# Cross-attention with the scores after the last key unit and one wide transpose for the last key; self-attention with four tiles weighed together

## The chip, the cores and the metric

The kernel runs on one core of a Trainium2 chip. A core has TensorE (PE, matrix products, with a weight load PEld beside it), VectorE (DVE), ScalarE (ACT), GpSimd (POOL), SyncE (SP, which issues transfers here) and 16 DMA engines. The metric is the device time of one launch in microseconds (us); the median of the runs is compared.

## The reference

One layer of a Perceiver on 64 sequences of 32 rows and 512 columns, each with 257 context rows of 256 columns:

```python
x = x + cross_attention(layernorm(x), ctx)   # 16 heads of 128
x = x + self_attention(layernorm(x))         # 16 heads of 32, over the 32 rows of a sequence
x = x + experts(layernorm(x))                # 8 experts, the best 2 per row
# cross_attention
q = rmsnorm((x @ Wq) per head) * gq;  k = rmsnorm((ctx @ Wk) per head) * gk;  v = ctx @ Wv
out = softmax(q @ k.T / sqrt(128)) @ v @ Wo
```

All of it is float32. The kernel splits each factor of a product into a high and a low part (hi, lo) and adds three products (`three_products`, L21 to L23).

## The kernel before, in words

The stages follow one another: queries (0 to 344 us), attend (344 to about 1670), project_values (to 1950), self_attend (to 2216), project_and_route (to 2300), experts (to 2587). The change touches attend and self_attend alone. Each engine has its own program, written by hand; semaphores join them. Nothing reorders: an engine runs its instructions in the order of its program.

**attend** takes the 64 sequences one by one (a "batch" here), in a loop by pairs (`by_pairs`). The queries have been multiplied with Wk in the stage before, so scores are products of the context with those (24 matmuls of 258 columns, `one` of PE). The norm of the keys still needs the keys themselves: eight "key units" of six matmuls each (`keys`, L723), whose results ACT squares (L801) and DVE sums by head (L868); POOL takes the roots (L998, L1002: k_rstd). In one turn PE makes batch b's attention and the keys of b + 1, in this order: scores of b; two transposes of the factors k_rstd (L720); key unit 0; four "spread" matmuls (L750) that lay a head's factor over its 32 rows, from 48 partitions (hi parts in 16, lo parts in 16 from 32 on); key units 1 to 4; eight transposes of the probabilities (L761); four transposes of the last column (L765); key units 5 to 7; the products with the context rows (14 matmuls, L777 for the 257th row). DVE scales the scores and takes each row's top (L890, a product that keeps a maximum), negates it (L893, minus_top), ACT takes the exponential (L830), DVE divides (L936, probs) and splits the transposed probabilities (L941). The context has 257 rows, two tiles of 128 and one row over: this row and its probabilities are kept as three parts on 65 partitions (row_parts, prob_parts), made anew in each batch (L841, L899, L901, L944). POOL makes the low parts of the query scores, of the transposed context and of the context rows (q_lo, ctx_t_lo, rows_lo). `within(i, k)` says if a batch exists.

**self_attend** takes 16 tiles of 128 rows (four sequences each), two at a time in eight blocks. In a block PE transposes the next block's normalised x, makes the scores of a tile (L1413, 32 records), and between these the six units of matmuls of the next block's queries, keys and values. `weigh` (L1419) multiplies the values of one tile with its probabilities for 8 heads at a time, twice per tile, after the first and the second unit; the probabilities lie in `own`, a mask of 128 x 128 per head that holds four blocks of 32 and zeros. Its 32 output rows go to one quarter of the partitions (`quadrant`). ACT copies them out (`regroup`, L1510); ACT and DVE place the probabilities in the mask (L1497, L1617).

Of the kernel before, what the change touches and what calls it, by code (L numbers as in the profile page):

```python
# [11 lines left out]
P = 128  # L12
# [484 lines left out]
def attend(nc, ctx_t, ctx_rows, ctx_last, last_t, wk, scores_scratch, values_scratch, wv, wv_hl, u_in, room,  # L497
# [20 lines left out]
    LAST = 2 * Q + 1  # L518
# [8 lines left out]
    with ExitStack() as stack:  # L527
# [8 lines left out]
        row_in = [mem.sbuf(f"row_in{i}", [LAST, C]) for i in range(2)]  # L536
        rows_hl = mem.pair("rows", [P, ST, C])
        row_parts = mem.sbuf("row_parts", [LAST, C], F32R)
# [18 lines left out]
        prob_parts = mem.sbuf("prob_parts", [LAST, H * Q], F32R)  # L557
        places = places_in(room)
        out_sb = [places(CC * H * Q).rearrange("p (c n) -> p c n", c=CC) for i in range(2)]
        spare = mem.sbuf("spare", [P, 1])  # L560
        zeros = mem.sbuf("zeros", [Q + H, L])
        spread_f32 = mem.sbuf("spread_f32", [Q + H, HG, P])
        spread = mem.sbuf("spread", [Q + H, HG, P], F32R)
        turned_parts = mem.sbuf("turned_parts", [Q + H, L], F32R)
        spare2 = mem.sbuf("spare2", [P, 1])
        ps_scores = mem.banks("ps_scores", HG)
# [17 lines left out]
        row_lo = mem.sem("row_lo")  # L584
# [6 lines left out]
        keys_root = mem.sem("keys_root")  # L591
        spread_filled = mem.sem("spread_filled")
        spread_made = mem.sem("spread_made")
        turned = mem.sem("turned")
# [5 lines left out]
        factor_out = mem.sem("factor_out")  # L600
        factor_last = mem.sem("factor_last")
# [36 lines left out]
        with nc.Block() as block:  # L638
            @block.sync
            def _(sp):  # L640
# [5 lines left out]
                def load_rows(i, k):  # L646
                    if within(i, k - 2):
                        sp.wait_ge(rows_lo, 2 * i + k - 1)
                        sp.wait_ge(row_lo, 2 * i + k - 1)
# [3 lines left out]
                    sp.dma_start(row_in[k % 2][0:LAST:Q, :],  # L653
                                 ctx_last[b].to_broadcast([3, C])).then_inc(rows_loaded[k % 2], 16)
# [21 lines left out]
                sp.wait_ge(padded, 3)  # L676
                load_rows(0, 0)
                load_q(0, 1)
                load_ctx_t(0, 2)

# [26 lines left out]
            def _(pe):  # L707
# [9 lines left out]
                def turn_factors(count, tiles):  # L717
                    pe.wait_ge(keys_root, ST * count + 1)
                    for t, factors in enumerate(tiles):
                        done = pe.transpose(ps_turn[1][0:H, t * P:(t + 1) * P], factors, ident[:, :])  # L720
                    done.then_inc(turned, 1)
# [13 lines left out]
                def one(i, k):  # L735
                    pe.wait_ge(q_lo, 2 * i + k + 1)
                    for g in range(HG):
                        for c in range(CC):
                            done = three_products(
                                pe, ps_scores[g][:, 0:SP2], [w[:, c, g * P:(g + 1) * P] for w in q_hl],  # L740
                                [w[:, c, :] for w in ctx_t_hl[k % 2]], c == 0, c == CC - 1)
                        done.then_inc(scores_ready, 1)
                    if within(i, k - 1):
                        pe.wait_ge(out_copied, CC * (2 * i + k))
# [9 lines left out]
                    if within(i, k + 1):  # L754
                        keys(i, k + 1, range(1, 5))
                    pe.wait_ge(factor_out, 2 * (2 * i + k) + 2)
                    for t in range(ST):
                        for g in range(HG):
                            if t == 0:
                                pe.wait_ge(probs_ready, HG * (2 * i + k) + g + 1)  # L760
# [9 lines left out]
                    pe.wait_ge(probs_lo, 3 * (2 * i + k) + 3)  # L770
                    pe.wait_ge(rows_lo, 2 * i + k + 1)
                    pe.wait_ge(row_lo, 2 * i + k + 1)
                    for c in range(CC):
# [3 lines left out]
                        pe.matmul(ps_turn[c][:, :], row_parts[:, c * P:(c + 1) * P], prob_parts[:, :],  # L777
# [7 lines left out]
                turn_factors(0, [last_rstd[:, :]])  # L785
# [6 lines left out]
                pe.wait_ge(last_kept, 1)  # L792
                by_pairs(pe, one, 1)

            @block.scalar
            def _(act):
# [12 lines left out]
                def turned_high(count, width):  # L809
                    act.wait_ge(turned, count + 1)  # L810
                    act.activation(turned_parts[0:H, 0:width], ps_turn[1][0:H, 0:width],  # L811
                                   ACT.Copy).then_inc(turned_hi, 1)

                def one(i, k):
                    turned_high(2 * i + k + 1, L)
                    squares(i, k + 1, range(0, 1))
                    if within(i, k - 1):
                        act.wait_ge(scores_scaled, HG * (2 * i + k))
                    for j in range(2):
                        act.wait_ge(factor_turned, 2 * (2 * i + k) + j + 1)  # L820
# [4 lines left out]
                    if within(i, k - 1):  # L825
                        act.wait_ge(probs_turned, 3 * (2 * i + k))
                    for g in range(HG):
                        if g % 2 == 0:
                            act.wait_ge(top_ready, 2 * (2 * i + k) + g // 2 + 1)
                        act.activation(probs[:, g, :], scaled[:, g, :], ACT.Exp, bias=minus_top[:, g:g + 1],  # L830
                                       accum_out=total[:, g:g + 1]).then_inc(exp_ready, 1)
                        if g == 1:
# [1732 lines left out]
```

## Time and profile before

| | us |
|---|---|
| median of 3 runs (lowest, highest) | 2587.54 (2587.24, 2588.82) |
| the profiled execution, its span | 2588.24, 2586.5 |
| attend, batch loop, PE busy | 1273.77 of 1281 |
| self-attention, blocks, PE busy | 215.56 of 231 |
| whole span: PE, DVE, ACT, POOL busy | 2435.8, 1599.5, 1203.0, 1077.3 |

The span is what the profiler saw of the device's work, a little shorter than the time that the run is given. A line of a timeline gives the start of an instruction in us from the span's start, how long it took, its engine, its line in the kernel, what it writes and reads, its shape, and in brackets how long the engine had been idle before it and what ended that. Matmuls overlap one another: a row's duration is longer than the step to the next row, so steps are read from starts. "x8" joins eight alike.

### The profile page before, as it was taken

What the parts mean: (1) busy time and instruction counts of PE and PEld (TensorE: products, weight loads), DVE (VectorE), ACT (ScalarE), POOL (GpSimd) and SP (SyncE); (2) the same over time, 40 slices, a digit from 0 to 9 for tenths busy, and PEclk for the clock granted to TensorE, in tenths of its full rate; (3) what the DMA queues carried; (4) which work ended last, traced back from release to release, by engine and by line L of the source; (5) the groups of instructions that cost most, each with busy time, mean ns of one, the idle gap of its engine ahead of it and who ended that gap; (6) DMA issues with size and microseconds to landing.
All of it is one profiled execution on the core that took longest, in us unless ns stands there. A gap on an engine that the chain in (4) does not pass through costs nothing. (4 is left out here: it accounts for less than half of the span.)

```text
span 2586.5 us, 43851 instructions
## 1 busy us (share of the span) xinstructions
PE 2435.8 (94%) x14003; PEld 2060.7 (80%) x14003; DVE 1599.5 (62%) x3764; ACT 1203.0 (47%) x2314; POOL 1077.3 (42%) x926
## 2 busy tenths in 40 slices
PE   7999969999999999999999999799998999768997
PEld 5888858888888888888888888688887888557896
DVE  6555546666666666666666666654445565575774
ACT  4333325555555555555555555543332444314664
POOL 3444435555555555555555555300000000023775
PEclk9999989999999999999999999899998999877998
DMA  4343342222222222222222222475541000453665
GB/s 154 115 122 117 110 148 70 77 73 73 84 86 73 73 73 92 79 73 73 82 89 73 73 73 91 124 200 146 137 107 49 1 1 1 159 187 66 114 115 82
DMA packets 211267, 241.74 MB, mean 93 GB/s; under 512 B 10560, under 2 KB 161280, under 8 KB 209920
## 3 DMA queue, kind: packets, MB, share of 16 engines
q1 hardware_dynamic: 200896, 216.73, 26.7%
q0 software_dynamic: 10304, 24.12, 5.4%
q8 instruction: 41, 0.67, 0.1%
q14 instruction: 26, 0.21, 0.0%
HBM read 152.74 MB, written 88.08 MB: 93 GB/s over the span
## 5 line engine op out<-in xcount | busy, mean ns | idle before, releaser
L801 ACT ACTIVATE a_k_sq<-a_ps_keys 128x512 f32<-128x512 f32 x516 | 306.2, 593 | 326.9 <-PE a_ps_keys L23 221.2
L21 PE MATMUL a_ps_keys<-a_wk_hi,a_ctx_t_hi 128*128 128x512 f32 x1024 | 422.6, 413 | 3.8 <-ACT a_k_sq L801 3.8
L23 PE MATMUL a_ps_keys<-a_wk_hi,a_ctx_t_lo 128*128 128x512 f32 x1024 | 405.0, 395 | 0.0
L22 PE MATMUL a_ps_keys<-a_wk_lo,a_ctx_t_hi 128*128 128x512 f32 x1024 | 404.2, 395 | 0.0
L868 DVE TENSOR_REDUCE a_k_ms<-a_k_sq 128x4 f32<-128x512 f32 x512 | 344.1, 682 | 80.2 <-ACT a_k_sq L801 61.0
L1002 POOL TENSOR_TENSOR a_k_rstd<-a_k_var,all_minus_half 128x16 f32<-128x16 f32 x128 | 372.7, 2912 | 14.5 <-PE a_ps_turn L720 4.1
L21 PEld LDWEIGHTS a_ps_keys<-a_wk_hi,a_ctx_t_hi 128*128 128x128 f32 x1024 | 192.9, 188 | 51.0 <-issue 4.1
L23 PEld LDWEIGHTS a_ps_keys<-a_wk_hi,a_ctx_t_lo 128*128 128x128 f32 x1024 | 192.9, 188 | 46.2
L22 PEld LDWEIGHTS a_ps_keys<-a_wk_lo,a_ctx_t_hi 128*128 128x128 f32 x1024 | 193.9, 189 | 37.0
L982 POOL TENSOR_TENSOR a_q_lo<-a_q_in,a_q_hi 128x1024 fp32r<-128x1024 f32 x64 | 160.7, 2511 | 117.5 <-DVE a_q_hi L906 117.5
L998 POOL TENSOR_TENSOR a_k_var<-a_k_ms,all_eps 128x16 f32<-128x16 f32 x128 | 27.5, 215 | 415.0 <-DVE a_k_ms L868 415.0
L1655 POOL TENSOR_TENSOR s_x_var<-s_moments,all_eps 128x2 f32<-128x2 f32 x8 | 1.6, 196 | 477.1 <-DVE s_moments L1554 477.1
L21 PE MATMUL a_ps_scores<-a_ctx_t_hi,a_q_hi 128*128 128x258 f32 x512 | 146.6, 286 | 0.7 <-ACT a_last_factor L861 0.7
L23 PE MATMUL a_ps_scores<-a_ctx_t_hi,a_q_lo 128*128 128x258 f32 x512 | 145.5, 284 | 0.0
L22 PE MATMUL a_ps_scores<-a_ctx_t_lo,a_q_hi 128*128 128x258 f32 x512 | 145.5, 284 | 0.0
L850 ACT ACTIVATE kept_x_res<-a_ps_turn 128x512 f32<-128x512 f32 x128 | 76.6, 599 | 131.7 <-PE a_ps_turn L777 131.7
L426 DVE CUSTOM_DVE_ANT_0 q_q_sq<-q_q_sb 128x128 f32<-128x128 f32 x256 | 66.3, 313 | 104.2 <-ACT q_q_sb L351 104.2
L482 POOL TENSOR_TENSOR q_q_rstd<-q_q_var,all_minus_half 128x4 f32<-128x4 f32 x64 | 65.6, 1026 | 155.6 <-DVE q_q_var L426 155.6
L830 ACT ACTIVATE a_probs<-a_scaled,a_minus_top 128x257 f32<-128x257 f32 x256 | 127.9, 502 | 0.8 <-DVE a_minus_top L893 0.8
L914 DVE TENSOR_TENSOR a_turned_parts<-a_ps_turn,a_turned_parts 16x256 fp32r<-16x256 f32 (+1 forms) x65 | 26.8, 413 | 156.7 <-ACT a_turned_parts L811 156.6
L2461 POOL DMA_INDIRECT out_x<-e_rows_room,e_added_to x46 | 93.7, 2037 | 63.6 <-ACT e_rows_room L2349 52.6
L351 ACT ACTIVATE q_q_sb<-q_ps_q 128x512 f32<-128x512 f32 x64 | 38.2, 598 | 156.9 <-PE q_ps_q L23 156.9
(301 smaller groups left out, 6838.4 us busy)
## 6 DMA issues: line engine op xcount, KB each, us to landing
scores_scratch<-q_staged SPq DMA_DIRECT2D x64, 512.0 KB, 4.1
a_q_in<-scores_scratch SPq DMA_DIRECT2D x64, 512.0 KB, 4.1
values_scratch<-kept_x_res SPq DMA_DIRECT2D x64, 512.0 KB, 2.9
ahead_u_in<-values_scratch SPq DMA_DIRECT2D x64, 512.0 KB, 5.2
a_ctx_t_in<-in_ctx_t SPq DMA_DIRECT2D x64, 258.0 KB, 4.2
a_rows_in<-in_ctx_rows SPq DMA_DIRECT2D x64, 256.0 KB
all_raw<-in_experts SPq DMA_DIRECT2D x8, 1473.5 KB, 7.0
q_x_in<-in_x SPq DMA_DIRECT2D x8, 512.0 KB, 5.6
```

The source lines that it names most:

```text
L21: pe.matmul(out, left_hi, right_hi, start=first, stop=False)
L22: pe.matmul(out, left_hi, right_lo, start=False, stop=False)
L23: return pe.matmul(out, left_lo, right_hi, start=False, stop=last)
L426: done = dve.tensor_tensor_reduce(q_sq[:, t, h, :], q_sb[:, n % 2, t, h, :], q_sb[:, n % 2, t, h, :], 1.0 / D, EPS, ALU.mult, ALU.add, q_v ...
L482: pool.tensor_tensor(q_rstd[:, n % 2, t, :], q_var[:, n % 2, t, :], minus_half[:, 0:4], ALU.pow).then_inc(q_root, 1)
L801: act.activation(k_sq[place][:, :], ps_keys[place][:, :], ACT.Square, scale=float(P) ** -0.5).then_inc(keys_squared, 1)
L830: act.activation(probs[:, g, :], scaled[:, g, :], ACT.Exp, bias=minus_top[:, g:g + 1], accum_out=total[:, g:g + 1]).then_inc(exp_ready, 1)
L850: act.activation(out_sb[k % 2][:, c, :], ps_turn[c][:, :], ACT.Copy).then_inc(out_copied, 1)
L868: dve.tensor_reduce(out, k_sq[place][:, :].rearrange("p (h d) -> p h d", h=4), AX_X, ALU.add).then_inc(keys_summed, 1)
L982: pool.tensor_tensor(q_hl[1][:, :, :], q_in[k % 2][:, :, :], q_hl[0][:, :, :].bitcast(F32), ALU.subtract).then_inc(q_lo, 1)
L1002: pool.tensor_tensor(k_rstd[:, t, :], k_var[:, t, :], minus_half[:, 0:1].to_broadcast([P, H]), ALU.pow).then_inc(keys_root, 1)
L2461: pool.indirect_dma_start(out=out[:, :], out_offset=bass.IndirectOffsetOnAxis(ap=routing.added_to[:, at:at + 1], axis=0), in_=y_sb[j % 2][ ...
```

## The change

In attend, the 257th row and its probabilities are put on all 128 partitions. The row parts are no longer made in each batch: all 64 last rows are split once at the start, written to a new DRAM tensor last_parts and read from there, three small transfers per batch. The last column of the probabilities is copied 32 times over by DVE (last_wide), PE transposes it in one 128 x 128 transpose into the first bank of the keys, ACT and DVE make its parts from there (last_signed, place_last). The spread matmuls and turned_parts are as wide as the partitions, zeros where there is nothing. The factors are transposed into spare columns of the scores' banks, so that ps_turn is not needed for them. Key units 1 to 6 run ahead of the probability transposes (FIRST = 7), unit 7 behind them, and the next batch's scores behind that and ahead of the products with the context rows. The negated top is made for one column at a time. ACT's copy of the second half of the output moves into the next turn. rows_high moves behind sums, rows_low behind q_low and ctx_t_low.

In self_attend, four tiles (two blocks) are weighed together in four quarters of four heads, each quarter 16 matmuls whose outputs go round the four quadrants of the partitions; this comes in every second block and once at the end. There are four masks and four value buffers, the loops are written out, POOL places quadrants 2 and 3, ACT copies a quarter out for 128 partitions, and the weights' staging buffers lie in the last two masks, which are cleared after them.

The diff, cut to its core:

```diff
 attend, PE
-                    turn_factors(2 * i + k + 1, [k_rstd[:, t, :] for t in range(ST)])
+                    turn_factors(i, k)
                     if within(i, k + 1):
                         keys(i, k + 1, range(0, 1))
-                    pe.wait_ge(turned_lo, 2 * i + k + 2)
+                    if within(i, k - 1):
+                        pe.wait_ge(out_copied, CC * b)
+                    pe.wait_ge(turned_lo, b + 2)
...
-                        keys(i, k + 1, range(1, 5))
+                        keys(i, k + 1, range(1, FIRST))
...
-                    for g in range(HG):
-                        done = pe.transpose(ps_scores[0][0:LAST, g * P:(g + 1) * P],
-                                            probs[:, g, L:S].to_broadcast([P, LAST]), ident[:, :])
-                    done.then_inc(probs_turned, 1)
+                    pe.wait_ge(last_widened, b + 1)
                     if within(i, k + 1):
-                        keys(i, k + 1, range(5, UNITS))
+                        pe.wait_ge(keys_squared, unit(i, k + 1, (FIRST - 1) // 2 * 2 + 1))
+                    pe.transpose(ps_keys[0][:, 0:P], last_wide[:, :],
+                                 ident[:, :]).then_inc(last_prob_turned, 1)
+                    if within(i, k + 1):
+                        keys(i, k + 1, range(FIRST, UNITS))
+                        scores(i, k + 1)
...
 attend, DVE
-                    dve.tensor_scalar(minus_top[:, 2 * j:2 * j + 2], top[:, 2 * j:2 * j + 2], -1.0, None,
-                                      ALU.mult).then_inc(top_ready, 1)
+                    for g in (2 * j, 2 * j + 1):
+                        dve.tensor_scalar(minus_top[:, g:g + 1], top[:, g:g + 1], -1.0, None,
+                                          ALU.mult).then_inc(top_ready, 1)
...
+                    dve.tensor_copy(last_wide[:, :].rearrange("p (g q) -> p g q", g=HG),
+                                    probs[:, :, L:S].to_broadcast([P, HG, Q])).then_inc(last_widened, 1)
+                    sums(i, k + 1, range(4, FIRST))
...
+                    place_last(i, k)
+                    sums(i, k + 1, range(FIRST, UNITS))
 attend, POOL
-                    rows_low(i, k)
                     if within(i, k + 1):
                         q_low(i, k + 1)
                     if within(i, k + 2):
                         ctx_t_low(i, k + 2)
+                    rows_low(i, k)
 attend, SP
+                    for r in range(ROLES):
+                        sp.dma_start(row_parts[k % 2][r:P:Q, :].bitcast(F32),
+                                     last_parts[b, r:r + 1, :].to_broadcast([HG, C])).then_inc(row_parts_in[k % 2], 16)
 self_attend, PE
-                    for h in range(half * H // 2, (half + 1) * H // 2):
-                        done = pe.matmul(ps_o[quadrant((T * k + t) % 4), h // 4 % 2, h % 4 * P:(h % 4 + 1) * P],
-                                         v_sb[k % 2][:, t, h * D:(h + 1) * D], own[t][:, h, :],
-                                         start=True, stop=True)
+                    for h in range(4):
+                        head = 4 * quarter + h
+                        for i in range(TOGETHER):
+                            v = v_sb[(T * group + i // T) % 4]
+                            done = pe.matmul(ps_o[quarter % 2][quadrant(i), h * P:(h + 1) * P],
+                                             v[:, i % T, head * D:(head + 1) * D], own[i][:, head, :],
+                                             start=True, stop=True)
...
+                            if group is not None and t == 0 and u < 2:
+                                weigh(group, 2 * u)
+                                weigh(group, 2 * u + 1)
+                for quarter in range(QUARTERS):
+                    weigh(GROUPS - 1, quarter)
 self_attend, POOL
+                pool.wait_ge(w_lo, PIECES)
+                for o in own[2:]:
+                    pool.memset(o[:, :, :], 0.0).then_inc(own_zeroed, 1)
```

What moves on the engines, where they wait or are waited for. PE in attend, at the probability transposes, before (a_ps_keys are key units, a_ps_turn the transposed probabilities):

```order
L23 MATMUL a_ps_keys<-a_wk_hi,a_ctx_t_lo 128x512
L761 MATMUL a_ps_turn<-all_ident,a_probs 128x128 x8
L765 MATMUL a_ps_scores<-all_ident,a_probs 65x128 x4
L21 MATMUL a_ps_keys<-a_wk_hi,a_ctx_t_hi 128x512
L22 MATMUL a_ps_keys<-a_wk_lo,a_ctx_t_hi 128x512
L23 MATMUL a_ps_keys<-a_wk_hi,a_ctx_t_lo 128x512
```

and now:

```order
L23 MATMUL a_ps_keys<-a_wk_hi,a_ctx_t_lo 128x512
L790 MATMUL a_ps_turn<-all_ident,a_probs 128x128 x8
L796 MATMUL a_ps_keys<-all_ident,a_last_wide 128x128
L21 MATMUL a_ps_keys<-a_wk_hi,a_ctx_t_hi 128x512
L22 MATMUL a_ps_keys<-a_wk_lo,a_ctx_t_hi 128x512
L23 MATMUL a_ps_keys<-a_wk_hi,a_ctx_t_lo 128x512
```

The four transposes of the last column are one, into the keys' bank, and it stands in front of the eighth key unit instead of the sixth.

PE in attend, behind the eighth key unit, before:

```order
L22 MATMUL a_ps_keys<-a_wk_lo,a_ctx_t_hi 128x512
L23 MATMUL a_ps_keys<-a_wk_hi,a_ctx_t_lo 128x512
L21 MATMUL a_ps_turn<-a_probs_hi,a_rows_hi 128x512
L22 MATMUL a_ps_turn<-a_probs_lo,a_rows_hi 128x512
L23 MATMUL a_ps_turn<-a_probs_hi,a_rows_lo 128x512
```

and now:

```order
L22 MATMUL a_ps_keys<-a_wk_lo,a_ctx_t_hi 128x512
L23 MATMUL a_ps_keys<-a_wk_hi,a_ctx_t_lo 128x512
L21 MATMUL a_ps_scores<-a_ctx_t_hi,a_q_hi 128x258
L22 MATMUL a_ps_scores<-a_ctx_t_lo,a_q_hi 128x258
L23 MATMUL a_ps_scores<-a_ctx_t_hi,a_q_lo 128x258
```

The products with the context rows (a_ps_turn) came next; now the scores of the next batch do, and the products follow these.

DVE in attend, from the end of the second pair of scaled scores to the sums behind the probabilities, before:

```order
L890 ISA a_top 128x1
L893 TENSOR_SCALAR a_minus_top<-a_top 128x2
L876 REGISTER_ALU
L868 TENSOR_REDUCE a_k_ms<-a_k_sq 128x4
L933 RECIPROCAL a_share<-a_total 128x4
L936 TENSOR_SCALAR a_probs<-a_probs,a_share 128x257 x4
L876 REGISTER_ALU
```

and now:

```order
L929 ISA a_top 128x1
L933 TENSOR_SCALAR a_minus_top<-a_top 128x1 x2
L907 TENSOR_REDUCE a_k_ms<-a_k_sq 128x4 x2
L938 CAST a_rows_hi<-a_rows_in 128x512
L907 TENSOR_REDUCE a_k_ms<-a_k_sq 128x4
L978 RECIPROCAL a_share<-a_total 128x4
L981 TENSOR_SCALAR a_probs<-a_probs,a_share 128x257 x4
L984 COPY a_last_wide<-a_probs 128x128
L907 TENSOR_REDUCE a_k_ms<-a_k_sq 128x4 x3
```

The negated tops are twice as many and half as wide; one sum and the splitting of the context rows (rows_hi) come ahead of the reciprocal, and the copy last_wide stands between the probabilities and the next sums.

PE in self_attend, at a weighing between two units of a block, before:

```order
L23 MATMUL s_ps_m<-s_x_hi,s_w_lo 128x256
L1430 MATMUL s_ps_o<-s_own,s_v_sb 32x128 x8
L21 MATMUL s_ps_m<-s_x_hi,s_w_hi 128x256
L22 MATMUL s_ps_m<-s_x_lo,s_w_hi 128x256
L23 MATMUL s_ps_m<-s_x_hi,s_w_lo 128x256
```

and now:

```order
L23 MATMUL s_ps_m<-s_x_hi,s_w_lo 128x256
L1483 MATMUL s_ps_o<-s_own,s_v_sb 32x128 x32
L21 MATMUL s_ps_m<-s_x_hi,s_w_hi 128x256
L22 MATMUL s_ps_m<-s_x_lo,s_w_hi 128x256
L23 MATMUL s_ps_m<-s_x_hi,s_w_lo 128x256
```

Eight matmuls for one tile became 32 for four tiles (two quarters); there are two such places in every second block instead of four in every block.

## Rows read from the trace of the kernel before

**Rows 1.** Busy us by stretch: PE, PEld, DVE, ACT, POOL; granted clock, DMA share.
```profile
384.00:1665.00 1281.00, 1273.77 (x6595) 1045.54 (x6596) 857.81 (x2164) 673.48 (x1531) 732.50 (x571) 1.00 0.24 79
...
1985.00:2216.00 231.00, 215.56 (x1916) 188.81 (x1915) 134.09 (x237) 106.19 (x179) 5.36 (x12) 0.98 0.00 1
```

**Rows 2.** PE in order of time, one batch: start us, us, engine, line, shape, count.
```profile
1008.52 0.28 PE L21 MATMUL a_ps_scores<-a_ctx_t_hi,a_q_hi 128*128 128x258 f32 x1
...
1011.38 0.38 PE L720 MATMUL a_ps_turn<-all_ident,a_k_rstd 128*16 128x128 f32 x2
...
1012.77 0.40 PE L23 MATMUL a_ps_keys<-a_wk_hi,a_ctx_t_lo 128*128 128x512 f32 x1
1013.09 0.74 PE L750 MATMUL a_ps_turn<-a_turned_parts,a_spread 48*128 48x256 f32 x4
1013.76 0.50 PE L21 MATMUL a_ps_keys<-a_wk_hi,a_ctx_t_hi 128*128 128x512 f32 x1
1014.10 0.39 PE L22 MATMUL a_ps_keys<-a_wk_lo,a_ctx_t_hi 128*128 128x512 f32 x1
...
1019.46 1.38 PE L761 MATMUL a_ps_turn<-all_ident,a_probs 128*128 128x128 f32 x8
1020.68 0.60 PE L765 MATMUL a_ps_scores<-all_ident,a_probs 128*65 128x128 f32 x4
1021.03 0.48 PE L21 MATMUL a_ps_keys<-a_wk_hi,a_ctx_t_hi 128*128 128x512 f32 x1
1021.35 0.39 PE L22 MATMUL a_ps_keys<-a_wk_lo,a_ctx_t_hi 128*128 128x512 f32 x1
...
1028.55 0.28 PE L21 MATMUL a_ps_scores<-a_ctx_t_hi,a_q_hi 128*128 128x258 f32 x1
```

**Rows 3.** DVE in order of time, same batch, and the next one's first row.
```profile
1015.25 0.72 DVE L893 TENSOR_SCALAR a_minus_top<-a_top 128x2 f32<-128x2 f32 x1
...
1016.24 0.08 DVE L890 DVE_READ_ACCUMULATOR2_ANT a_top<- 128x1 f32 x1
...
1016.69 0.54 DVE L893 TENSOR_SCALAR a_minus_top<-a_top 128x2 f32<-128x2 f32 x1
...
1018.88 1.14 DVE L936 TENSOR_SCALAR a_probs<-a_probs,a_share 128x257 f32<-128x257 f32 x4
...
1026.13 0.69 DVE L868 TENSOR_REDUCE a_k_ms<-a_k_sq 128x4 f32<-128x512 f32 x1 [0.71 <-ACT a_k_sq L801]
1028.85 0.43 DVE L898 CAST a_rows_hi<-a_rows_in 128x512 fp32r<-128x512 f32 x1 [2.03 <-PE a_ps_turn L777]
```

**Rows 4.** POOL in order of time, same batch.
```profile
1013.43 2.52 POOL L982 TENSOR_TENSOR a_q_lo<-a_q_in,a_q_hi 128x1024 fp32r<-128x1024 f32 x1 [1.83 <-DVE a_q_hi L906]
1015.89 1.31 POOL L987 TENSOR_TENSOR a_ctx_t_lo<-a_ctx_t_in,a_ctx_t_hi 128x516 fp32r<-128x516 f32 x1
...
1027.19 2.91 POOL L1002 TENSOR_TENSOR a_k_rstd<-a_k_var,all_minus_half 128x16 f32<-128x16 f32 x1
```

**Rows 5.** The page's costliest groups: busy us, mean ns of one, idle before.
```profile
L801 ACT ACTIVATE a_k_sq<-a_ps_keys 128x512 f32<-128x512 f32 x516 | 306.2, 593 | 326.9 <-PE a_ps_keys L23 221.2
```

**Rows 6.** PE in order of time in the self-attention, blocks 0 and 2.
```profile
1985.42 1.17 PE L1413 MATMUL s_ps_s<-s_qk_t 32*128 32x128 f32 x32
...
1995.64 1.17 PE L1413 MATMUL s_ps_s<-s_qk_t 32*128 32x128 f32 x32
...
2040.64 1.17 PE L1413 MATMUL s_ps_s<-s_qk_t 32*128 32x128 f32 x32
...
2045.18 1.94 PE L1430 MATMUL s_ps_o<-s_own,s_v_sb 128*32 128x128 f32 x16
...
2054.98 1.17 PE L1413 MATMUL s_ps_s<-s_qk_t 32*128 32x128 f32 x32
```

**Rows 7.** PE's waits in the self-attention blocks: us in total, times, longest us.
```profile
PE s_ps_o L1430 <- ACT kept_mixed L1510: 8.6, 5, 3.0
```

**Rows 8.** DVE at the start of the self-attention, in order of time.
```profile
1957.43 4.20 DVE L1562 TENSOR_SCALAR s_x_norm<-kept_x_res,s_moments,s_x_var 128x512 f32<-128x512 f32 x2 [1.09 <-POOL s_x_var L1658]
```

More of the change, by code:

```diff
@@ L715, in last_keys, with turn_factors @@
                     done.then_inc(keys_ready, 1)
[L717 to L720, printed above, removed]
+                def turn_factors(i, k):
+                    b = 2 * i + k
+                    pe.wait_ge(keys_root, ST * b + ST + 1)
+                    for t in range(ST):
+                        done = pe.transpose(ps_scores[0:H, t, SPARE:SPARE + P], k_rstd[:, t, :], ident[:, :])
                     done.then_inc(turned, 1)
@@ L1433, in weigh @@
                     done.then_inc(out_ready, 1)
-                x_transposes(0, 0)
+                x_transposes(0)
                 for u in range(UNITS):
-                    unit(0, 0, u)
-                def stage(i, k):
-                    follows = within(i, k + 1)
+                    unit(0, u)
+                for n in range(BLOCKS):
+                    follows = n + 1 < BLOCKS
+                    group = finished_group(n)
                     if follows:
-                        x_transposes(i, k + 1)
+                        x_transposes(n + 1)
@@ L1457, in _ @@
+                        for u in range(3):
+                            if follows:
+                                unit(n + 1, 3 * t + u)
+                            if group is not None and t == 0 and u < 2:
[3 more added lines that the diff above has]
+                    weigh(GROUPS - 1, quarter)
             @block.scalar
@@ L1642, in stage @@
+                        norm_apply(1)
+                    keep(0, u)
+                for n in range(BLOCKS):
+                    if n + 1 < BLOCKS:
+                        x_low(n + 1)
+                    for t in range(T):
+                        shift(n, t)
+                        keep(n + 1, 3 * t)
+                        normalise(n, t)
+                        keep(n + 1, 3 * t + 1)
                         if t == 0:
-                            norm_stats(i, k + 2)
+                            norm_stats(n + 2)
@@ L1664, in _, with place @@
-                root(0, 1)
-                by_pairs(pool, lambda i, k: root(i, k + 2))
+                        pool.wait_ge(x_root, n + 1)
+                def place(n, t):
+                    tile = T * n + t
+                    pool.wait_ge(probs_turned, tile + 1)
+                    if tile >= TOGETHER:
+                        pool.wait_ge(out_ready, QUARTERS * (tile // TOGETHER))
+                    for b in (2, 3):
+                        pool.tensor_copy(own[tile % TOGETHER][quadrant(b), :, quadrant(b)],
+                                         probs_t[quadrant(b), :, :]).then_inc(own_by_pool, 1)
+                        pool.wait_ge(own_by_pool, 2 * tile + b - 1)
@@ new lines, in _ @@
+                root(0)
+                for o in own[0:2]:
+                    pool.memset(o[:, :, :], 0.0).then_inc(own_zeroed, 1)
+                root(1)
+                pool.wait_ge(w_lo, PIECES)
+                for o in own[2:]:
+                    pool.memset(o[:, :, :], 0.0).then_inc(own_zeroed, 1)
+                pool.wait_ge(own_zeroed, TOGETHER)
+                for n in range(BLOCKS):
+                    for t in range(T):
+                        place(n, t)
+                        if t == 0:
+                            root(n + 2)
```

520 lines of the change are left out of this document (259 added, 261 removed).

## The prediction

> **What bounds the kernel now.** I read the table of stretches first. In the batch loop of the cross-attention TensorE (PE) is busy 1273.77 of 1281.00 us at a granted clock of 1.00, VectorE (DVE) 857.81, GpSimd (POOL) 732.50 and ScalarE (ACT) 673.48; in the blocks of the self-attention PE is busy 215.56 of 231.00, DVE 134.09, ACT 106.19 and POOL 5.36 [rows 1]. So both stages that the change touches are bound by PE. Work that leaves PE is gained in full, as long as the other engines still come in time. Next I read PE in order of time through one batch: the scores of one batch start at 1008.52 and those of the next at 1028.55, a period of 20.03 us, and no row between them shows a wait [rows 2]. The period is a sum of matmuls and of short breaks between them.
>
> **Attend, PE.** The usual step between key matmuls is 0.233: the 24 after the spread take 1019.46 − 1013.76 = 5.70, the first of them 0.34, so (5.70 − 0.34) / 23. Where a matmul of another tile shape comes or goes, the step is longer: 1012.77 to 1013.09 is 0.32, 1013.76 to 1014.10 is 0.34 and 1021.03 to 1021.35 is 0.32, each some 0.09 to 0.11 over the usual [rows 2].
> - Removed: the four transposes of the last column, 65 columns wide: 1021.03 − 1020.68 = 0.35, and the break of 0.09 behind them: −0.44.
> - Changed: the four spread matmuls take 0.67 on 48 partitions (1013.09 to 1013.76), with breaks of 0.09 ahead and 0.11 behind. On 128 partitions they have the shape of the rest. Each streams 256 columns; the nearest rows are the scores with 258 columns, 24 in 1011.38 − 1008.52 = 2.86, or 0.119 each [rows 2]. So 4 × 0.119 = 0.48 for 0.87: −0.39. Bounds: 0 if the time isn't due to the shape, −0.39 if it is. I take −0.39, as the eight 128x128 transposes, whose shape is that of the keys, follow them without a break (1019.46 − 1013.76 leaves none over).
> - Added: one transpose of last_wide. Eight of the kind take 1020.68 − 1019.46 = 1.22, so +0.15.
> - The sum is −0.68, a period of 19.35. With 63 batches that have a follower: −42.8 us.
>
> **Do the others come in time?** I lay the batch out from the start of the factor transposes (t = 0, 1011.38). PE's new order puts the probability transposes 0.39 earlier and two units of six matmuls (2 × 1.395) later: 1019.46 − 1011.38 − 0.39 + 2.79 = 10.48, the last transpose 1.22 later at 11.70. DVE: its first minus_top starts at 3.87 [rows 3]. That op, of two columns, is 0.72 and 0.54 long here, while POOL's q_lo (to 1015.95) and ctx_t_lo (to 1017.20) run; the first ends where q_lo ends, so it is held by POOL [rows 3, 4]. The change makes two ops of one column out of each. Their cost is not in the trace: from 0.08, the one-column read of the accumulator at 1016.24, which ran in the middle of ctx_t_lo and wasn't held, to held until POOL's op ends. I take 0.17, twice that row, which is the nearest in size and place, and keep the other end as a rival. Then 3.87 + 0.34, the two scaled products 0.72 (1015.97 to 1016.69), + 0.34 = 5.3; two sums at 0.69 [rows 3] 6.7; rows_hi 0.43 7.1; a third sum 7.8; probs 1.14 from 8.0 [rows 3] to 9.2; the copy last_wide, a quarter of rows_hi's columns, about 0.3, 9.5; the fourth sum 10.2. The square of key unit 6 waits for that sum and for unit 6 (10.48) and takes 0.59 [rows 5]: 11.2 or so, and PE asks for it at 11.70. It holds with 0.5 to spare. It is the new tight wait: behind it on PE stand the last transpose, key unit 7, the scores of the next batch and the products with the values.
>
> The scores now stand between unit 7 and the value products, so that the split probabilities have 2.86 more to arrive, and the four new place_last operations on DVE, which I bound by 0.2 to 0.69 each from the sums' rows, end near 14.1, with the value products at 16.1. The last sum then ends at 14.8, and POOL's root is done 3.28 after such a sum (1026.13 + 0.69 to 1027.19 + 2.91) [rows 3, 4], at 18.1; the next factor transposes come at 19.36. DVE sheds the splitting of the last row and column. The three small DMAs more per batch stand in SP's queue, which has a whole batch for them. Start-up pays the last rows' way through DRAM and new fills on POOL, which I put at +1.5 (0 to 4), and the last batch, where PE waits anyway, gives back 1.5.
>
> **Self-attention, PE.** Without a weighing, score to score is 1995.64 − 1985.42 = 10.22; with two of them 2054.98 − 2040.64 = 14.34, so one is 2.06, 16 records of 1.94 [rows 6]. They all go to one 32-column quadrant per tile. The change interleaves four tiles over four quadrants, 32 records a quarter. No row shows column quadrants at work together. The nearest is the score: 32 records, four row quadrants in turn, in 1.17 [rows 6]. The far bound is one after another, 32 × 0.117 = 3.75, with 0.117 from 1.94 less the last one's way out, over 16. I take about 1.0 for a quarter, 2.05 for a pair with its breaks and 4.1 for a group, as the score's row is the near kin: quadrants in turn. In blocks 0 to 6, 26 weighings go (−53.6) and 3 groups come (+12.3): −41.3. The last group stands at the end, where ACT's regroup is on the path; PE waited 8.6 us in five waits for it before [rows 7]. The four last quarters alternate between two banks; I take −2.5 of a possible 0 to −5. POOL's copies for quadrants 2 and 3 cost at most some 1.3 each (its ctx_t_lo with 516 columns [rows 4]); POOL has 14 us per tile. The fills of two more masks fall on x_norm of block 1, which in block 0 took 4.20 for two tiles, beside the two fills that POOL makes now, where 512 columns of rows_hi take 0.43 [rows 3, 8]: I take +2, of 0 to +3.3.
>
> For four column tiles the Trainium skill (TensorE: Matmul & The Clock Gate, Part 3) gives 2.38 times for three; carried to four, an estimate of 3.2 times would make a quarter 1.2 and the sum 3 us longer. No row of this trace shows it.
>
> **The sum**, against the profiled execution of 2588.24 (median of the runs 2587.54, so within 0.7): 2588.2 − 42.8 − 1.5 + 1.5 − 41.3 − 2.5 + 2 = 2503.6.
>
> **Rivals.**
> - *Slower: POOL's root holds DVE.* In the new order rows_lo and the first root come right behind rows_hi and the third sum: root from 8.6 to 11.5 (2.9 each [rows 4]), where probs and last_wide run. If it holds them as q_lo holds minus_top, last_wide ends near 12.7, the sum 13.3, unit 6's square 13.8, and PE stands 2.1 a batch: 63 × 2.1 = 132, **2636**. It decides from 84.6 / 63 = 1.34 a batch on; if only last_wide is held (11.8, square 13.0) the stall is 1.3 and nothing is gained, **2586**. Against it: rows_hi at 1028.85 took its 0.43 in the middle of a root (1027.19 to 1030.10) [rows 3, 4]. The Trainium skill (SBUF — State Buffer, Who interferes with whom) says that DVE in a two-port mode and GpSimd shut each other out for a whole instruction; the minus_top rows agree, the rows_hi row doesn't.
> - *One-column minus_top is held.* The first waits for q_lo (4.57), the second for ctx_t_lo (5.82), the scaled products follow to 6.5 and the last two end at 6.9 instead of 5.3. 1.6 less the 0.5 to spare is 1.0 or so a batch: **2567**. For it: the two-column op is held [rows 3].
> - *The spread gains nothing* on 128 partitions: −0.29 a batch, **2528**.
> - *Column quadrants go one after another*: 2.75 more for each of 16 quarters, +44: **2547**.
>
> **Chances.** Forecast 0.63, spread 0.08, column quadrants 0.08, minus_top 0.10, all held by the root 0.05, only last_wide held 0.03, others 0.03. The range from 2490 (the self-attention's tail and the fills at their good ends, the root earlier) to 2550 holds the forecast, the spread and the quadrants, 0.79. A measurement here tells 0.2% or 5 us from no change: faster 0.91, same 0.03, slower 0.06.
>
> **What would show it.** A batch period of 19.35 on PE, with the four spread matmuls at 0.48; any stall at the transpose of last_wide or at the probability transposes names a rival, by the DVE operation that runs long next to a POOL one. In the self-attention: 32 records in about 1.0, and a weighing of two quarters between units in about 2.05, in every second block only. The forecast fails if PE waits in the batch loop by more than a few tenths, or if a quarter takes over 2 us.

## The result and the profile after

The changed kernel takes 2485.73 us (median of 4 runs, 2483.54 to 2488.03) against 2588.18 beside it: a ratio of 0.9604, with a 95% interval of 0.9587 to 0.962. That is 102.5 us less where 84.6 were forecast, and 4 us below the low end of the range. The profiled execution took 2488.03, its span is 2486.3.

Where the 100.2 us between the two spans lie, from the start of the same instruction in both traces:

| stretch | before | after | change | forecast |
|---|---|---|---|---|
| to the first factor transposes of attend | 388.7 | 391.2 | +2.4 | +1.5 |
| 63 batches, first to last factor transposes | 1265.2 | 1203.1 | −62.1 | −42.8 |
| last batch, to the first value product | 25.1 | 25.0 | −0.1 | −1.5 |
| project_values | 275.8 | 276.5 | +0.8 | 0 |
| self-attention, start to the first scores | 30.7 | 32.5 | +1.8 | +2 |
| self-attention, seven blocks | 203.0 | 162.7 | −40.2 | −41.3 |
| self-attention, last block and its end | 28.5 | 23.5 | −5.0 | −2.5 |
| to the first matmul of project_and_route | 8.0 | 10.0 | +1.9 | 0 |
| the rest | 361.6 | 361.9 | +0.3 | 0 |

Seven of the nine lines are within 2 us of the forecast; the end of the self-attention missed by 2.5 and came out at its bound; the batch loop gave 19.3 us more. (In the eighth line the profile shows PE waiting for a transfer of the next stage, 10.1 us before and 11.4 now.) So the batch of the changed kernel comes first. PE in order of time (compare [rows 2]):

```profile
1001.62 0.38 PE L746 MATMUL a_ps_scores<-all_ident,a_k_rstd 128*16 128x128 f32 x2
...
1002.99 0.39 PE L23 MATMUL a_ps_keys<-a_wk_hi,a_ctx_t_lo 128*128 128x512 f32 x1
1003.22 0.64 PE L779 MATMUL a_ps_turn<-a_turned_parts,a_spread 128*128 128x256 f32 x4
1003.70 0.39 PE L21 MATMUL a_ps_keys<-a_wk_hi,a_ctx_t_hi 128*128 128x512 f32 x1
1003.93 0.39 PE L22 MATMUL a_ps_keys<-a_wk_lo,a_ctx_t_hi 128*128 128x512 f32 x1
...
1011.83 0.39 PE L23 MATMUL a_ps_keys<-a_wk_hi,a_ctx_t_lo 128*128 128x512 f32 x1
1012.06 1.04 PE L790 MATMUL a_ps_turn<-all_ident,a_probs 128*128 128x128 f32 x8
1012.93 0.31 PE L796 MATMUL a_ps_keys<-all_ident,a_last_wide 128*128 128x128 f32 x1
1012.99 0.49 PE L21 MATMUL a_ps_keys<-a_wk_hi,a_ctx_t_hi 128*128 128x512 f32 x1
1013.32 0.40 PE L22 MATMUL a_ps_keys<-a_wk_lo,a_ctx_t_hi 128*128 128x512 f32 x1
...
1020.61 0.38 PE L746 MATMUL a_ps_scores<-all_ident,a_k_rstd 128*16 128x128 f32 x2
```

From one pair of factor transposes to the next it is 1020.61 − 1001.62 = 18.99 us where 19.35 were forecast. (Every second batch is 19.15, at the loop's turn; before, 20.06 and 20.11 alternate. The mean of 62 went from 20.08 to 19.07.) The spread takes 0.48 and the steps ahead and behind it are the usual 0.23: as forecast. The wide transpose costs 0.06 (1012.93 to 1012.99), and from the key matmul behind it to the next one it is 0.33, 0.10 over the usual: together 0.16, close to the 0.15 of the forecast, which had no break in it. The eight probability transposes, which nobody touched, take 1012.93 − 1012.06 = 0.87 instead of 1.22 [rows 2]. That is the whole difference, with the four transposes of the last column and the break behind them (0.44) gone: −0.44 − 0.39 + 0.16 − 0.35 = −1.02, and 20.03 − 1.02 = 19.01.

The other engines in that batch. DVE (compare [rows 3]), then POOL (compare [rows 4]), then ACT:

```profile
1005.55 0.21 DVE L933 TENSOR_SCALAR a_minus_top<-a_top 128x1 f32<-128x1 f32 x2
...
1009.59 1.14 DVE L981 TENSOR_SCALAR a_probs<-a_probs,a_share 128x257 f32<-128x257 f32 x4
1010.76 0.23 DVE L984 COPY a_last_wide<-a_probs 128x128 f32<-128x128 f32 x1
1010.95 1.28 DVE L907 TENSOR_REDUCE a_k_ms<-a_k_sq 128x4 f32<-128x512 f32 x2
```

```profile
1010.09 2.90 POOL L1064 TENSOR_TENSOR a_k_rstd<-a_k_var,all_minus_half 128x16 f32<-128x16 f32 x1
```

```profile
1012.26 0.60 ACT L837 ACTIVATE a_k_sq<-a_ps_keys 128x512 f32<-128x512 f32 x1 [0.80 <-DVE a_k_ms L907]
```

The one-column negated tops take 0.21 a pair, not held. The probabilities end at 1010.73, 1.3 us before PE comes to them. POOL's root runs from 1010.09 to 1012.99, and probs, last_wide and the sums beside it are as long as ever. The square of key unit 6 ends at 1012.86 and PE takes the wide transpose at 1012.93: the tight wait of the forecast is tight, and holds. (The square's row names DVE's sums as what it waited for. But in the program the square of unit 6 needs only the sum of unit 4, the first of the two in DVE's row of 1010.95, which ended near 1011.6; the last matmul of unit 6 ended at 1011.83 + 0.39 = 1012.22. So it was unit 6 itself that the square waited for.)

The self-attention, PE in order of time (compare [rows 6]); the wait at its end (compare [rows 7]); and DVE and POOL at its start (compare [rows 8]):

```profile
1950.43 1.17 PE L1466 MATMUL s_ps_s<-s_qk_t 32*128 32x128 f32 x32
...
1971.87 1.17 PE L1466 MATMUL s_ps_s<-s_qk_t 32*128 32x128 f32 x32
...
1976.40 1.95 PE L1483 MATMUL s_ps_o<-s_own,s_v_sb 128*32 128x128 f32 x64
1978.28 0.39 PE L21 MATMUL s_ps_m<-s_x_hi,s_w_hi 128*128 128x256 f32 x1
```

```profile
PE s_ps_o L1483 <- ACT s_own L1548: 12.2, 1, 12.2
```

```profile
1898.42 4.13 DVE L1606 TENSOR_SCALAR s_x_norm<-kept_x_res,s_moments,s_x_var 128x512 f32<-128x512 f32 x2 [1.09 <-POOL s_x_var L1688]
1898.44 3.83 POOL L1704 MEMSET s_own<- 128x2048 f32 x2
...
1922.38 4.13 DVE L1606 TENSOR_SCALAR s_x_norm<-kept_x_res,s_moments,s_x_var 128x512 f32<-128x512 f32 x2 [1.09 <-POOL s_x_var L1688]
```

The same for block 1 in the kernel before:

```profile
1981.72 1.00 DVE L1562 TENSOR_SCALAR s_x_norm<-kept_x_res,s_moments,s_x_var 128x512 f32<-128x512 f32 x2 [1.09 <-POOL s_x_var L1658]
```

Two quarters, 64 records, take 1978.28 − 1976.40 = 1.88 with the step to the next matmul, 0.029 a record, where one quadrant took 0.117. A block without weighing is 1971.87 − 1950.43 = 21.44 long. At the end PE waits 12.2 us in one piece for the two last tiles' softmax, where before it had weighings to do and waited for ACT's copies between them. The fills on POOL now stand beside both normalisations: that of block 1, which had no fills beside it before and took 1.00, takes 4.13 as well.

### The profile page after: what moved, and what is told of

Same layout as the page of the kernel before. It is cut to its first block and busy times, and to the rows that moved or that the text cites. A ratio compares the mean times of both kernels' runs of the same rounds, so it can differ in the third digit from the quotient of the medians.

```text
span 2486.3 us, 43627 instructions
## 1 busy us (share of the span) xinstructions
PE 2325.5 (94%) x13811; PEld 1998.8 (80%) x13811; DVE 1548.2 (62%) x3993; ACT 1156.7 (47%) x2266; POOL 1111.2 (45%) x961
## 5 line engine op out<-in xcount | busy, mean ns | idle before, releaser
L962 DVE TENSOR_TENSOR a_turned_parts<-a_ps_scores,a_turned_parts 16x256 fp32r<-16x256 f32 x64 | 26.5, 414 | 295.8 <-ACT a_turned_parts L854 295.8
L1059 POOL TENSOR_TENSOR a_k_var<-a_k_ms,all_eps 128x16 f32<-128x16 f32 x128 | 36.0, 281 | 256.8 <-DVE a_k_ms L907 256.8
L1053 POOL TENSOR_TENSOR a_rows_lo<-a_rows_in,a_rows_hi 128x512 fp32r<-128x512 f32 x64 | 83.1, 1298 | 69.0 <-DVE a_rows_hi L938 69.0
```

Source lines behind the costliest of these rows:

```text
L1053: pool.tensor_tensor(rows_hl[1][:, :, :], rows_in[k % 2][:, :, :], rows_hl[0][:, :, :].bitcast(F32), ALU.subtract).then_inc(rows_lo, 1)
```

## The experiments

The theory after the result (A): in the kernel before, the eight transposes were not 1.22 us of work, they followed DVE's probabilities, which ended at 1018.88 + 1.14 = 1020.02 while the transposes had begun at 1019.46 [rows 2, 3]. The rival (B): a 128x128 transpose is dearer next to transposes of another shape, and removing those made the eight cheaper.

The trace of the kernel before bears on this when the eight are read one by one, in windows so narrow that the row falls apart:

```profile
1019.46 0.27 PE L761 MATMUL a_ps_turn<-all_ident,a_probs 128*128 128x128 f32 x1
1019.56 0.32 PE L761 MATMUL a_ps_turn<-all_ident,a_probs 128*128 128x128 f32 x1
1019.81 0.33 PE L761 MATMUL a_ps_turn<-all_ident,a_probs 128*128 128x128 f32 x1
1020.07 0.33 PE L761 MATMUL a_ps_turn<-all_ident,a_probs 128*128 128x128 f32 x1
1020.24 0.38 PE L761 MATMUL a_ps_turn<-all_ident,a_probs 128*128 128x128 f32 x2
```

The steps are 0.10, 0.25, 0.26, 0.17 and from then on (1020.68 − 1020.24) / 4 = 0.11. They are long while probabilities still come, the last at 1020.02; the four transposes behind that cost 0.11 each, as all eight do in the changed kernel (0.87 / 8). And since each row is longer (0.32, 0.33) than the step behind it (0.25, 0.26), PE never counts as idle. Four runs test it by moving one thing each.

**The kernel before, one key unit more ahead of the transposes.**

```diff
-                        keys(i, k + 1, range(1, 5))
+                        keys(i, k + 1, range(1, 6))
...
-                        keys(i, k + 1, range(5, UNITS))
+                        keys(i, k + 1, range(6, UNITS))
```

(ACT's squares and DVE's sums are split at the same unit.)

> The kernel before with key units 1 to 5 (instead of 1 to 4) ahead of the probability transposes, nothing else. Theory A, a hidden wait: the eight transposes took 1.22 us only because DVE's probabilities came while they ran; with one unit (1.39 us) more ahead they take 0.87 as in the changed kernel, 0.35 less a batch, about 2566 us, unless the products with the context rows now wait for the split probabilities, which have 1.4 us less. Theory B, the transposes cost 1.22 by themselves where a transpose of another shape follows: they stay at 1.22, 2588 us.

Measured: 2563.79 us against 2589.21 (ratio 0.9898, 0.9882 to 0.9915), 25.4 less. PE at the transposes:

```profile
1010.51 1.04 PE L761 MATMUL a_ps_turn<-all_ident,a_probs 128*128 128x128 f32 x8
1011.38 0.60 PE L765 MATMUL a_ps_scores<-all_ident,a_probs 128*65 128x128 f32 x4
```

They take 1011.38 − 1010.51 = 0.87, with the 65-column transposes still behind them. B falls. This one moved unit gives a quarter of what the whole change gives, and it is the part that the forecast left out: 0.35 × 63 = 22 (between the traces the 63 batches are 23.1 shorter).

**The kernel before, negated tops of one column.**

```diff
-                    dve.tensor_scalar(minus_top[:, 2 * j:2 * j + 2], top[:, 2 * j:2 * j + 2], -1.0, None,
-                                      ALU.mult).then_inc(top_ready, 1)
+                    dve.tensor_scalar(minus_top[:, 2 * j:2 * j + 1], top[:, 2 * j:2 * j + 1], -1.0, None, ALU.mult)
+                    dve.tensor_scalar(minus_top[:, 2 * j + 1:2 * j + 2], top[:, 2 * j + 1:2 * j + 2], -1.0, None,
+                                      ALU.mult).then_inc(top_ready, 1)
```

> The kernel before with the negated top made for one column at a time, nothing else. Theory A: one-column operations aren't held by POOL (0.2 for a pair instead of 0.72 and 0.54), the probabilities come some 0.8 us earlier, the transposes no longer wait for them and take 0.87 instead of 1.22: about 2566 us. Theory B (transposes cost 1.22 by themselves): DVE's rows get shorter, the time stays 2588 us.

Measured: 2582.93 us against 2589.21 (0.9974, 0.9962 to 0.9985): 6 less, where 22 were expected. PE, then DVE:

```profile
1017.48 1.27 PE L761 MATMUL a_ps_turn<-all_ident,a_probs 128*128 128x128 f32 x8
1018.59 0.60 PE L765 MATMUL a_ps_scores<-all_ident,a_probs 128*65 128x128 f32 x4
```

```profile
1013.27 0.15 DVE L893 TENSOR_SCALAR a_minus_top<-a_top 128x1 f32<-128x1 f32 x1
...
1016.57 0.18 DVE L934 RECIPROCAL a_share<-a_total 128x4 f32<-128x4 f32 x1 [1.53 <-ACT a_probs L830]
1016.78 1.14 DVE L937 TENSOR_SCALAR a_probs<-a_probs,a_share 128x257 f32<-128x257 f32 x4
```

The rows of L893 are short and no longer held, as expected. But DVE then waits 1.53 us for ACT's exponentials where it had waited 0.85 before, and the reciprocal starts only 0.1 us earlier in the batch. The transposes take 1.11: 0.11 × 63 = 7, which is what was measured. The expectation counted what DVE saved and did not ask what was late next; ACT was.

**The changed kernel, transposes moved back.** In two kernels the eight transposes stand ahead of key units 5 and 6, or of 6 alone:

```diff
-                        keys(i, k + 1, range(1, FIRST))
+                        keys(i, k + 1, range(1, 5))
...
                         done.then_inc(probs_turned, 1)
+                    if within(i, k + 1):
+                        keys(i, k + 1, range(5, FIRST))
                     pe.wait_ge(last_widened, b + 1)
```

> The changed kernel with the eight probability transposes moved back, ahead of key units 5 and 6, where they stood before; the wide transpose stays ahead of unit 7. Theory A: PE comes to them at 7.7 us of the batch and the last probability at 9.1, so they take about 1.9 to 2.0 instead of 0.87, 1.1 us a batch, about 2555 us. Theory B (own cost): 0.87 to 1.22, 2486 to 2508 us.

> The changed kernel with the eight probability transposes ahead of key unit 6 instead of behind it. PE comes to them at 9.0 us of the batch, the last probability at 9.1: by the hidden-wait theory a loss of 0 to 0.3 a batch, 2486 to 2505 us; with own cost 2486 us.

Measured: 2620.26 us with two units behind (slower than the kernel before: 1.0115, 1.0098 to 1.0132), 2539.75 with one (0.9808, 0.9795 to 0.9821). Both expectations were too low. PE of the first, then of the second:

```profile
1012.03 1.55 PE L790 MATMUL a_ps_turn<-all_ident,a_probs 128*128 128x128 f32 x8 [0.56 <-DVE a_probs L983]
1013.34 0.48 PE L21 MATMUL a_ps_keys<-a_wk_hi,a_ctx_t_hi 128*128 128x512 f32 x1
...
1017.05 0.33 PE L798 MATMUL a_ps_keys<-all_ident,a_last_wide 128*128 128x128 f32 x1 [0.69 <-ACT a_k_sq L839]
```

```profile
1017.10 1.04 PE L790 MATMUL a_ps_turn<-all_ident,a_probs 128*128 128x128 f32 x8
1017.89 0.47 PE L21 MATMUL a_ps_keys<-a_wk_hi,a_ctx_t_hi 128*128 128x512 f32 x1
...
1020.21 0.33 PE L798 MATMUL a_ps_keys<-all_ident,a_last_wide 128*128 128x128 f32 x1 [0.69 <-ACT a_k_sq L839]
```

Idle time counts from the end of the matmul before, which lies 0.39 − 0.23 = 0.16 behind the usual step; so the step is longer by the idle time and 0.16. With two units behind, the step to the transposes is 0.56 + 0.16 = 0.72 longer and the eight take 1.31 instead of 0.87: A again, 1.16 of the (2620.26 − 2485.73) / 63 = 2.1 a batch. But both kernels also show 0.69 of idle time at the wide transpose, for ACT's square of unit 6: 0.85 in the step. In the changed kernel the eight transposes stand between unit 6 and the wide transpose, and their 0.87 us are what hides that square. Moved away, the wait is bare. The rest is the step behind the moved transposes, 0.31 in both kernels and so some 0.1 over the usual: 1.16 + 0.85 + 0.1 = 2.1. With one unit behind, the transposes don't wait and take 0.79: 0.85 + 0.1 − 0.08 = 0.87, of (2539.75 − 2485.73) / 63 = 0.86 a batch. So the seven units ahead of the transposes do two things: the probabilities are there, and the square is covered. The expectations had the first alone.

**The changed kernel, spread on 48 partitions.**

```diff
-                        done = pe.matmul(..., spread[:, g, :],
-                                         turned_parts[:, :], start=True, stop=True)
+                        done = pe.matmul(..., spread[0:Q + H, g, :],
+                                         turned_parts[0:Q + H, :], start=True, stop=True)
```

> The changed kernel with the spread matmuls on 48 partitions instead of 128. If the shape costs what the trace of before showed (0.09 ahead, 4 of 0.167, 0.11 behind: 0.87 against 0.48), the batch is 0.39 longer and the time about 2510 us. If it costs nothing: 2486 us.

Measured: 2506.98 us, 21.3 over the changed kernel, 0.34 a batch (between the two traces the 63 batches differ by 25.1, 0.40 each). PE:

```profile
1015.22 0.40 PE L23 MATMUL a_ps_keys<-a_wk_hi,a_ctx_t_lo 128*128 128x512 f32 x1
1015.55 0.74 PE L779 MATMUL a_ps_turn<-a_turned_parts,a_spread 48*128 48x256 f32 x4
1016.21 0.51 PE L21 MATMUL a_ps_keys<-a_wk_hi,a_ctx_t_hi 128*128 128x512 f32 x1
1016.56 0.39 PE L22 MATMUL a_ps_keys<-a_wk_lo,a_ctx_t_hi 128*128 128x512 f32 x1
```

0.33 ahead, 0.66 for the four and 0.35 behind are back. It is the shape of these four that costs. This term of the forecast was 0.39.

**The changed kernel, negated tops of two columns.**

```diff
-                    for g in (2 * j, 2 * j + 1):
-                        dve.tensor_scalar(minus_top[:, g:g + 1], top[:, g:g + 1], -1.0, None,
-                                          ALU.mult).then_inc(top_ready, 1)
+                    dve.tensor_scalar(minus_top[:, 2 * j:2 * j + 2], top[:, 2 * j:2 * j + 2], -1.0, None,
+                                      ALU.mult).then_inc(top_ready, 2)
```

> The changed kernel with the negated top made for two columns at once, as before. It is held by POOL then, 0.5 to 0.7 instead of 0.2, twice, so that the probabilities come about 0.9 later (10.0 instead of 9.1 us of the batch) and PE comes to them at 10.4. Theory A, the cover holds: 2486 us, within 4. Theory B, DVE's later sums make the sixth square late for the wide transpose: 0.3 to 0.8 a batch, 2505 to 2536 us.

Measured: 2486.43 us, no difference. DVE, POOL and PE:

```profile
1005.94 0.59 DVE L932 TENSOR_SCALAR a_minus_top<-a_top 128x2 f32<-128x2 f32 x1
...
1007.34 0.46 DVE L932 TENSOR_SCALAR a_minus_top<-a_top 128x2 f32<-128x2 f32 x1
```

```profile
1003.98 2.52 POOL L1042 TENSOR_TENSOR a_q_lo<-a_q_in,a_q_hi 128x1024 fp32r<-128x1024 f32 x1 [2.30 <-DVE a_q_hi L950]
1006.48 1.29 POOL L1047 TENSOR_TENSOR a_ctx_t_lo<-a_ctx_t_in,a_ctx_t_hi 128x516 fp32r<-128x516 f32 x1
```

```profile
1012.38 1.04 PE L790 MATMUL a_ps_turn<-all_ident,a_probs 128*128 128x128 f32 x8
1013.27 0.33 PE L796 MATMUL a_ps_keys<-all_ident,a_last_wide 128*128 128x128 f32 x1
```

The first ends at 1006.53, POOL's q_lo at 1006.50; the second at 1007.80, ctx_t_lo at 1007.77. So two columns are held and one column isn't, in the same place. The Trainium skill (SBUF — State Buffer, Who interferes with whom) says that the two engines shut each other out when DVE is in a two-port mode; the two-column rows agree, each ending 0.03 behind POOL's. That the one-column form is outside that mode is not shown here. PE still takes the eight transposes in 0.89 and comes to the wide one without a wait: the cover holds, and this part of the change is worth nothing where it stands.

**The parts alone.** The changed attend with the old self-attention, and the reverse:

> The changed attend with the self-attention of before. By the two traces attend is worth 2.5 - 62.2 and about nothing behind it: about 2528 us. If the parts lean on each other (clock, transfers) it is off from that by more than 3 us.

> The attend of before with the changed self-attention. By the two traces +1.8 at its start, -40.2 in the blocks, -5.0 at its end and +2.0 in the wait for a transfer of the next stage: about 2547 us.

Measured: 2527.63 us (0.9755, 0.9739 to 0.9772) and 2547.07 (0.9829, 0.9812 to 0.9845), against 2590.96 beside them: 63.3 and 43.9 less, together 107.2 against 102.5 to 105.8 for both at once. The parts add up within the runs' spread.

**The changed kernel, quarters weighed tile by tile.**

```diff
-                    for h in range(4):
-                        head = 4 * quarter + h
-                        for i in range(TOGETHER):
+                    for i in range(TOGETHER):
+                        for h in range(4):
+                            head = 4 * quarter + h
```

> The changed kernel with the 16 matmuls of a quarter ordered tile by tile (four heads into one quadrant, then the next quadrant) instead of going round the quadrants. If it is the going round that makes 64 records take 1.95 us, they take up to 7.5 (0.117 each): 5.5 more for each of 8 pairs of quarters, about 2530 us. If quadrants run side by side in any order: 2486 us.

Measured: 2502.97 us, 17.2 over the changed kernel. PE, one pair of quarters and what follows:

```profile
1973.46 4.33 PE L1483 MATMUL s_ps_o<-s_own,s_v_sb 128*32 128x128 f32 x64
1977.72 0.39 PE L21 MATMUL s_ps_m<-s_x_hi,s_w_hi 128*128 128x256 f32 x1
```

64 records take 1977.72 − 1973.46 = 4.26, between the 1.88 of going round and the 7.5 expected of one after another: 0.067 a record. Going round the quadrants matters, but runs of four heads still take only 57% of the price of one after another.

**The changed kernel, mask fills behind the normalisations; then also the last block's tiles interleaved.**

```diff
                 root(0)
+                pool.wait_ge(x_normed, T)
                 for o in own[0:2]:
...
                 pool.wait_ge(w_lo, PIECES)
+                pool.wait_ge(x_normed, 2 * T)
                 for o in own[2:]:
```

The second kernel adds, in block 7, the collecting and the top of the second tile ahead of the division of the first on DVE and ACT.

> The changed kernel with both pairs of mask fills on POOL behind DVE's normalisation of the tiles that they ran beside. If the fills hold DVE (two tiles took 4.13 instead of about 1.0), both normalisations shrink by about 3 us, the first of them on the way of the first transposes: 3 to 5 us less, about 2481 to 2483 us. If something else paces them: no change.

> The changed kernel once more, unaltered, so that the next one is compared with it on one chip: about 2486 us.

> The changed kernel with the mask fills behind the normalisations and, in the last block of the self-attention, the second tile's scores collected and their top taken before the first tile is normalised, so that ACT's and DVE's turns of the two tiles overlap while PE waits. If the 12.2 us wait at the end is the two tiles' chains one after the other, some 2 to 3 us of it go; with the 5 to 7 of the fills about 2477 us. If the wait is bound by DVE's work alone, only the fills' part: about 2479 us.

Measured: 2478.96 us for the fills (0.9579, 0.9566 to 0.9592, against the kernel before). Side by side, 2478.37 for both (2476.26 to 2479.22) and 2483.43 for the changed kernel unaltered (2481.01 to 2486.39). DVE at the start with the fills later, and PE's wait at the end with the tiles interleaved:

```profile
1896.89 1.00 DVE L1606 TENSOR_SCALAR s_x_norm<-kept_x_res,s_moments,s_x_var 128x512 f32<-128x512 f32 x2 [1.08 <-POOL s_x_var L1688]
```

```profile
PE s_ps_o L1483 <- ACT s_own L1548: 11.3, 1, 11.3
```

The normalisation of two tiles takes 1.00 instead of 4.13, and the stretch to the first scores 27.4 instead of 32.5: the fills held DVE, and the 5 us are had for two waits. Interleaving the last tiles saved less than the 2 to 3 us expected: from the last scores to the first weighing it is 13.33 in the changed kernel and in the one with the fills alone, and 12.48 with the tiles interleaved, 0.85 less (the wait 11.3 for 12.2). The medians of the two edited kernels, 0.6 apart, can't tell that from nothing. DVE still finished the whole division of the first tile before it subtracted the top of the second. A version 5 us under the changed kernel is there, at the edge of what is measured; the rest of the tail stays open.

## Why the prediction was right or wrong

- **What bounds the kernel: right.** PE in both stages, and work that left PE came out in full.
- **The step that failed: "no row between them shows a wait", and with it the eight transposes "1.22", which the sum carried over unchanged.** They held a wait of 0.35 for the probabilities. The row joins eight transposes and gives a start and a length; the first needs the first head group's probabilities, the fourth the last one's. PE shows no idle time there, as the overlapping rows cover it. Yet the rows at hand were enough: probabilities to 1020.02, transposes from 1019.46 [rows 2, 3], and the price a transpose, 1.22 / 8 = 0.15, against 0.35 / 4 = 0.09 for the ones behind it. The changed order, two units later, lifts that wait by itself: 22 us, which the forecast didn't have. With it the sum would have been 2481.6; the time was 2485.7.
- **Spread: right**, 0.39, and the run on 48 partitions shows the cause.
- **Removed and added transposes: right in sum by luck.** From the end of the eight to the second key matmul behind it was 1021.35 − 1020.68 = 0.67 [rows 2] and is 1013.32 − 1012.93 = 0.39: −0.28 for −0.44 + 0.15 = −0.29. But the break of 0.09, which the forecast put down to another tile shape and took off, still stands behind the wide transpose, whose shape is that of the keys. The wide transpose itself costs 0.06; its 0.15 was 1.22 / 8, with a share of the hidden wait in it. The two errors cancel.
- **Does everyone come in time: right in the outcome, off in the margin, by the same term.** The square of unit 6 was forecast to end 11.2 us into the batch and ended at 1012.86 − 1001.62 = 11.24. But PE, forecast at 11.70, came at 11.31, as the eight transposes were 0.35 shorter: 0.07 to spare instead of 0.5. The two kernels with the transposes moved back show what that wait costs once bare, 0.85 a batch.
- **Rival, the root holds DVE: didn't come**; probs 1.14, last_wide 0.23 beside a root. Rival, one-column top held: didn't come; and even the two-column form, held for 0.59 and 0.46, cost nothing in its run. Rival, the spread gains nothing: refuted by the run on 48 partitions. Rival, quadrants one after another: refuted; even the unfavourable order is faster than that.
- **Self-attention: right.** −40.2 for −41.3; the quarter 0.94 for 1.0. The estimate of 1.2 from the Trainium skill (TensorE: Matmul & The Clock Gate, Part 3, 2.38 times for three column tiles) was too slow here: 7.5 / 1.88 is 4.0 times for four.
- **The self-attention's start, +2: right in size and cause**: block 1's normalisation went from 1.00 to 4.13, and the run with the fills later takes both normalisations' extra time away. **Its end: −5.0 for −2.5**, at the bound; the gap to the next stage, where PE waits for a transfer, took 1.9 of it back.
- **Attend's start and last batch**: +2.4 for +1.5, and −0.1 for −1.5; the last batch gave nothing back. No run looked into this.
- **The range** ended at 2490 because its low end took only the small terms at their best (2503.6 − 2.5 − 2 = 2499 for the tail and the fills; the rest stood on a root that comes earlier, which was given no price); no bound was kept for the transposes, whose cost had been taken as known.

## What to carry to other kernels

Before a group of instructions is carried through a sum as work, divide its length by its count and set the last thing it reads beside its start: a row that joins several can hide a producer's pace, and here no list of waits showed it. Taken apart, its steps did. When a step is moved, ask what it had been covering, too; here the eight transposes hid a square that cost 0.85 us a batch once bare. And when one engine's chain gets shorter, look for who is late next before the gain is counted.

## What the runs showed that had not been expected

A two-column operation of DVE is held until POOL's operation ends (0.59, 0.46), and two of one column in the same place take 0.21 together. Four column quadrants in turn cost 0.029 us a record, runs of four matmuls in each 0.067, a single quadrant 0.117. Behind a 128x128 float32 transpose the next key matmul's step is 0.10 longer although its shape is the same, so the break that follows a transpose isn't one of shape alone; its cause was not tried. Nor does every other shape bring a break: in the kernel before, the products of the 65-partition row parts are followed at the usual step, 1028.55 − 1028.32 = 0.23 [rows 2].

```profile
1028.32 0.40 PE L777 MATMUL a_ps_turn<-a_prob_parts,a_row_parts 65*128 65x512 f32 x1
```
